# RWKV-6 mixing with expert layer: the sums mix + x on VectorE, constant products in TensorE's order, large transfers tied to TensorE's progress

**Trace summary.** The page is one execution under the profiler, slowest core; times in us unless marked ns, Lnnn a source line. Parts: engine busy times, 40 slices in busy tenths (PEclk is TensorE's granted clock), DMA queues, the critical chain, the costliest instruction groups (busy, mean ns, idle before and its releaser), DMA issues. The chain is left out here.

```text
span 1550.1 us, 40336 instructions
## 1 busy us (share of the span) xinstructions
PE 1218.1 (79%) x17494; PEld 894.9 (58%) x17494; DVE 1011.9 (65%) x2194; ACT 727.6 (47%) x1218; POOL 580.9 (37%) x447
## 2 busy tenths in 40 slices
PE   4788998899899899889989973220999999999800
PEld 1354665566466566556646662120888888988800
DVE  4555767676576676766866642775666667667468
ACT  1233455355355435535544632441657557566426
POOL 5212313322331331421323211204567667677322
PEclk7888989898898988998998965555999999999955
DMA  4102202211210220220221100703346456465385
GB/s 113 41 3 56 66 11 69 71 28 46 71 49 26 72 71 11 65 71 18 57 72 32 49 24 30 289 1 109 94 122 177 132 151 173 120 171 157 46 255 192
DMA packets 96033, 132.22 MB, mean 85 GB/s; under 512 B 12912, under 2 KB 75504, under 8 KB 95344
## 3 DMA queue, kind: packets, MB, share of 16 engines
q1 hardware_dynamic: 72432, 91.09, 19.8%
q0 software_dynamic: 14912, 30.16, 8.4%
q10 hardware_dynamic: 8512, 8.39, 1.6%
HBM read 77.43 MB, written 35.39 MB: 73 GB/s over the span
## 5 line engine op out<-in xcount | busy, mean ns | idle before, releaser
L608 POOL TENSOR_TENSOR mix<-mix,xT 128x1024 f32<-128x1024 f32 x80 | 173.1, 2177 | 391.1 <-DVE mix L831 391.1
L304 PEld LDWEIGHTS LV<-R,K 64*32 64x32 f32 x9728 | 109.7, 108 | 94.7 <-issue 47.9
L304 PE MATMUL LV<-R,K 64*32 64x32 f32 x9728 | 125.6, 203 | 40.7 <-issue 28.3
L831 DVE SCALAR_TENSOR_TENSOR mix<-FB,cols,xx 128x512 f32<-128x512 f32 x160 | 111.3, 745 | 56.9 <-PE FB L353 56.4
L1565 PE MATMUL YB<-w2h,hh 128*128 128x256 f32 x512 | 144.1, 281 | 0.0
L1565 PE MATMUL YB<-w2l,hh 128*128 128x256 f32 x512 | 142.8, 279 | 0.0
L1565 PE MATMUL YB<-w2h,hl 128*128 128x256 f32 x512 | 142.8, 279 | 0.0
L1346 POOL DMA_INDIRECT tmp_acc<-yg,tokadd x64 | 108.1, 1690 | 42.5 <-DVE yg L1472 23.6
L1331 POOL DMA_INDIRECT crow<-tmp_cum,idx x64 | 81.9, 1280 | 94.5 <-DVE idx L1423 75.3
L1454 DVE TENSOR_TENSOR hl<-hid,hh 128x512 fp32r<-128x512 f32 x128 | 86.0, 695 | 47.9 <-ACT hh L1402 47.7
L1339 POOL DMA_INDIRECT xg<-tmp_table,tok x64 | 85.3, 1333 | 77.1 <-DVE idx L1423 62.4
(11 more groups left out here) (242 smaller groups left out, 2916.9 us busy)
## 6 DMA issues: line engine op xcount, KB each, us to landing
fw<-in_fc1T SPq DMA_DIRECT2D x16, 1024.0 KB
fw<-in_fc2T SPq DMA_DIRECT2D x16, 1024.0 KB
tmp_table<-table SPq DMA_DIRECT2D x16, 544.0 KB, 5.7
tmp_acc<-zeros POOLq DMA_DIRECT2D x4, 2080.0 KB, 17.1
xT<-in_xT SPq DMA_DIRECT2D x16, 512.0 KB, 4.7
loras<-lora_h SPq DMA_DIRECT2D x128, 64.0 KB, 2.0
loras<-lora_l SPq DMA_DIRECT2D x128, 64.0 KB, 2.0
xtok<-in_x SPq DMA_DIRECT2D x16, 512.0 KB, 4.6
```

The lines of the kernel that those rows point to most:

```text
L304: ins = mm(LV[s0:s0 + w, par, o:o + w], k[i, hp, t0 + s0:t0 + s0 + w], r[i, hp, t0 + tt:t0 + tt + w], start=True, stop=True, tile_position ...
L608: me.did(g.tensor_tensor(mix[f][:, :, :], mix[f][:, :, :], xT[:, n % 2, :, 1:T + 1], ALU.add), "front", f"x{f}")
L831: me.did(v.scalar_tensor_tensor(mix[f][:, hp, :], bank[:, :], col(MAA[f], hp), xx[:, hp, :], ALU.add, ALU.mult), "front", f"m_{f}{hp}")
```

**Old kernel.**

| what | value |
|---|---|
| median of 3 runs | 1536.9 us (1533.17 to 1541.41) |
| the profiled execution's own time, and its span | 1551.89 us, 1550.1 us |
| TensorE busy, share of the span | 1218.1 us, 79% |
| VectorE, ScalarE, GpSimd busy | 1011.9, 727.6, 580.9 us |
| granted clock of TensorE, mean of the span | 0.862 |
| slices with clock 0.50 and TensorE fully busy | 492 to 500 us, again 552 to 556 us: one round is about 56 us |

**Computes.**

```python
# x: 16 x 512 x 256 (B, T, C); 4 heads of 64 channels
xx = concatenate([zeros_like(x[:, :1]), x[:, :-1]], axis=1) - x
lora = tanh((x + xx * maa_x) @ maa_w1).reshape(B, T, 5, 32)
mw, mk, mv, mr, mg = einsum('btfd,fdc->fbtc', lora, maa_w2)
xw = x + xx * (maa_w + mw)          # and xk, xv, xr, xg in the same way
r, k, v = xr @ Wr, xk @ Wk, xv @ Wv
g = tanh(xg @ gate_w1) @ gate_w2
wdec = exp(-exp(time_decay + tanh(xw @ decay_w1) @ decay_w2))
# per head, over T:  y = r (S + u k v);  S = wdec S + k v
y = wkv6(r, k, v, wdec, u)
x = layernorm(x + (groupnorm(y) * g) @ Wo)
x = layernorm(x + expert_ffn(x))    # 16 experts, each takes its best tokens
```

**Modification.** GpSimd's part of the front is removed; VectorE does each sum right after the two products of its mix. TensorE's order gets six pieces W a round: each waits until the next FB bank is free, and writes two products of 128x512 of the constant `w2s` into it, which nobody reads. The load of `xT` waits in addition for level 32 of the back two rounds earlier in count, the store of the normed rows for `k1` of a later front, and `xtok` is issued before the small transfers instead of after. The orders of TensorE, ScalarE, VectorE, GpSimd and SyncE are written anew.

```diff
-DVE_FRONT = [f"m_{f}{h}" for f in MIX_ORDER for h in range(HP)] + ["d", "a1", "r2", "k2", "w2"]
-POOL_FRONT = [f"x{f}" for f in MIX_ORDER]
+DVE_FRONT = [s for f in MIX_ORDER for s in (f"m_{f}0", f"m_{f}1", f"x{f}")] + ["d", "a1", "r2", "k2", "w2"]
...
-AHEAD = {"L": 2, "P": 2, "F": 1, "B": 0, "T": -1, "K": 2, "I": 2, "X": 0, "S": -1}
+AHEAD = {"L": 2, "P": 2, "F": 1, "B": 0, "T": -1, "K": 2, "I": 2, "X": 0, "S": -1, "W": 0}
 TURNS = {
-    "pe": "FFBFFFBFFTBTFFBTBFBTBFBFFBBBTBTLTLFTF",
-    "act": "TFFFTTFBBBFFBBFTTTTTFTLLFTFF",
-    "dve": "FFFTTBTBTBFBBTTBBBBTBBBTBTFPPFFFLTLT",
-    "pool": "FFFTTFTTF",
-    "sp": "IKXS",
+    "pe": "FBWFWWBWFWFBWFFBTFTFBTFBFTBFBFFBBTBLLTBTFTF",
+    "act": "FTFFTBTBBFFBBFFTTTTLTFFTLFTF",
+    "dve": "FFBFFBBFFTBTBTBTBFTFTBBTBBTBTBFPPFFLFFTLT",
+    "pool": "TTTT",
+    "sp": "IXKS",
 }
...
-    def take(self, me, job, n):
+    def free(self, me):
 
         if len(self.uses) >= len(self.banks):
             old, m = self.uses[-len(self.banks)]
             me.need(*self.reader[old], m)
-        self.of[job, n] = self.banks[len(self.uses) % len(self.banks)]
+        return self.banks[len(self.uses) % len(self.banks)]
+
+    def take(self, me, job, n):
+
+        self.of[job, n] = self.free(me)
...
-                me.need("pool", "front", "xw", n)
-                me.need("pool", "front", "xg", n)
+                me.need("dve", "front", "xw", n)
+                me.need("dve", "front", "xg", n)
...
-            rounds(TURNS["pe"], L=lora_of, F=front, B=back, T=tail)
+            def keep_clock(n):
+
+                for _ in range(TURNS["pe"].count("W")):
+                    bank = FB.free(me)
+                    for i in (0, 1):
+                        mm(bank[:, :], w2s[:, 2, 0:P], w2s[:, 2 * i:2 * i + 2, :].rearrange("p f n -> p (f n)"), start=True,
+                           stop=True)
+                    yield
+
+            rounds(TURNS["pe"], L=lora_of, F=front, B=back, T=tail, W=keep_clock)
...
             def xT_ahead(n):
                 if n:
+                    me.need("pe", "back", "l32", n - 2)
                     load_xT(n)
                 yield
...
                 me.need("dve", "tail", "probs", n)
+                if n + 3 < NB:
+                    me.need("pe", "front", "k1", n + 3)
                 sp.dma_start(io["table"][n * T:n * T + T, :].rearrange("(c p) d -> p c d", p=P), table[:, :, :])\
...
-            def front(n):
-                for f in MIX_ORDER:
-                    me.need("dve", "front", f"m_{f}1", n)
-                    me.arrived(xT_in, 16 * (n + 1))
-                    me.did(g.tensor_tensor(mix[f][:, :, :], mix[f][:, :, :], xT[:, n % 2, :, 1:T + 1], ALU.add),
-                           "front", f"x{f}")
-                    yield
...
                                                       ALU.add, ALU.mult), "front", f"m_{f}{hp}")
+                    yield
+                    me.need("dve", "front", f"m_{f}1", n)
+                    me.did(v.tensor_tensor(mix[f][:, :, :], mix[f][:, :, :], xT[:, n % 2, :, 1:T + 1], ALU.add), "front",
+                           f"x{f}")
                     yield
```

More of the change, by code:

```diff
@@ L270, in stage_a @@
                  ("pe", "front"): PE_FRONT, ("act", "front"): ACT_FRONT, ("dve", "front"): DVE_FRONT,
-                 ("pool", "front"): POOL_FRONT, ("pe", "back"): PE_BACK, ("act", "back"): ACT_BACK,
+                 ("pe", "back"): PE_BACK, ("act", "back"): ACT_BACK,
                  ("dve", "back"): DVE_BACK, ("pe", "tail"): PE_TAIL, ("act", "tail"): ACT_TAIL,
@@ L377, in front @@
                 yield
-                me.need("pool", "front", "xk", n)
+                me.need("dve", "front", "xk", n)
                 for hp in range(HP):
@@ L386, in front @@
                 yield
-                me.need("pool", "front", "xr", n)
+                me.need("dve", "front", "xr", n)
                 for hp in range(HP):
@@ L398, in front @@
                 yield
-                me.need("pool", "front", "xv", n)
+                me.need("dve", "front", "xv", n)
                 for j in range(2):
@@ L510, in load_xT @@
             def load_xT(n):
-                me.need("pool", "front", "xv", n - 2)
+                me.need("dve", "front", "xv", n - 2)
                 sp.dma_start(xT[:, n % 2, :, 1:T + 1], xT_dram[:, :, n * T:n * T + T]).then_inc(xT_in, 16)
@@ L624, in tail @@
                 yield
-            rounds(TURNS["pool"], F=front, T=tail)
+            rounds(TURNS["pool"], T=tail)
         @block.scalar
```

**Outcome.** The edit saved 2.7% of the run time.

The changed kernel takes 1502.6 us as the median (1490.2 to 1506.7); the kernel before took 1539.9 us beside it on the same chip. The ratio is 0.9733, 95% interval 0.969 to 0.978. Ratios here leave out executions that the chip disturbed, so they are not exactly the quotient of the medians.

The account below looks back on a forecast made before the run. TensorE was taken to bound the scan stage; per round, waits give 1 us, the clock 2 to 4, constants cost 1 to 2: about 2.5 us over 16 rounds, 40 us, hence 1496 us, range 1445 to 1545.

Parts of the forecast that it names:

- The price of the sums: Scan stage, VectorE: each of five sums a round costs 1.5 to 3.2 us there, adding 7.5 us a round to VectorE.
- TensorE bounds the stage: Scan stage, 150 to 950 us: TensorE, busy 716 of 800 us at mean clock 0.90, sets the time.
- the clock: TensorE's low-clock stretches in each round: constant products and new order lift them, winning 2 to 4 us a round.
- Shorter hand-overs: Mixes to TensorE: each hand-over some 0.7 us shorter, the 21.6 us of first-mix waits about halved, 1 us a round.
- Constants and tied transfers: TensorE's round: twelve constant products, 6 us, partly displace real work, costing 1 to 2 us a round; tied transfers unpriced.

**Why the prediction was right in its time and wrong in its account.**

**Main cause.** The gain comes from two parts of the change, the new order of the engines and the five sums on VectorE. A kernel with only these two, without the constant products and without the tied transfers, takes 0.9731 of the time before (interval 0.966 to 0.980), as the whole change does (0.9733). By the traces, one execution each, the first stage of that kernel ends 12 us later than the changed kernel's (923.0 and 911.2 us; before 963.6), and only the expert stages behind it, which the change does not touch, were 12 us shorter on its chip; so up to that much of the gain may be the tied transfers'. Alone the order gives 0.9878 and the sums in the old order 0.9925. The product of the two is 0.980; whether they help each other beyond that is within the intervals and stays open.

**How it works, by VectorE's account.** A round fell from 54.4 to 50.7 us. VectorE's busy time in it hardly changed (37.9 and 38.6 us) though it took over five sums of 1.22 us, 6.1 us in all; its idle time fell from 16.5 to 12.1 us. Some 0.75 us of the difference is that the traced execution of the kernel before was 12 us longer than its median. The busy time stayed because GpSimd's sums had been stretching VectorE's other instructions. In the kernel before, `xx` lasted 3.22 us and lasts 1.23 us with the sums gone from GpSimd; `yvar`, twice a round, 1.02 and 0.17 us; `R`, six times a round, 742 and 695 ns. That is 2.0 + 1.7 + 0.3 = 4.0 us a round given back. In the new order the sums on GpSimd would cost more: with the order alone, `R` lasts 1131 ns, `zT` 1443 instead of 682 ns and `xx` 3219 ns, 2.6 + 1.5 + 2.0 = 6.1 us a round, just what the sums cost on VectorE. That stretching costs time is shown by adding sums of constants to GpSimd in the changed kernel, which nobody waits for: VectorE's busy time rose by 5.7 us a round and the ratio from 0.9733 to 1.0054, although these sums were a larger dose than the original ones (195 us of GpSimd's time in 700, against 139).

**The Trainium skill on this.** The Trainium skill's page "SBUF — State Buffer", section "SBUF: two separate sides", says that VectorE and GpSimd share one pair of ports as "an **exclusive lock**, not a bandwidth split", and that a VectorE instruction with two SBUF inputs is kept out for the whole of a GpSimd instruction that reads SBUF, if that one started first. For the sums the traces agree: an `xx` that started 0.02 us behind a sum of 2.35 us lasted 3.41 us, on the mean `xx`, `R` and `zT` with two SBUF inputs grew (to 3219, 1131 and 1443 ns with the order alone), and the products of the mixes, which read one operand from PSUM, stayed at 741 to 745 ns in all ten kernels. For GpSimd's small powers the trace differs: by the profile's times `R` lasted 0.72 us in the middle of two `yrs` (128x8, 516.63 to 520.02 us in the kernel before), so not every GpSimd instruction that reads SBUF held it up.

**The price of the sums: the term that was mis-sized.** The prediction bounded a sum on VectorE by 1.5 to 3.2 us and added 7.5 us a round to VectorE. It is 1.22 us, and 0.7 us net a round after what is given back. The upper bound was `xx` at 3.2 us, taken as the price of such an instruction. It was the symptom: in the kernel before an instruction on 128x1024 lasted more than four times as long as `R` on 128x512 (753 ns), because GpSimd's sums held it up. The Trainium skill's page "VectorE: DVE Perf Modes", section on the TRN2 errata, gives (N+151)/0.96 ns for a float32 sum of two tensors, which is 1224 ns here as an estimate; the trace agrees with 1223.

**"TensorE bounds the stage": the step that failed.** The prediction took TensorE's 90% busy share and its stretches at the lower clock as what a round is made of, and expected 2 to 4 us a round from the clock. The clock did rise, from 0.92 to 0.98 in 150 to 850 us, as forecast, but the gain does not hang on it. The changed kernel without the constants has a clock of 0.95 and takes 0.970 of the time before. The order alone runs at 0.91, lower than before, and is faster (0.9878); the change with its sums on GpSimd runs at 0.98 and gains only 0.5%. From kernel to kernel time and clock go different ways. TensorE also has slack in the round. The twelve constant products keep it busy for 4.0 us a round (55.3 us in 700), and with them taken out or put in the time moves by nothing measurable: TensorE is idle for 2.9 us a round with them and 5.4 without, so 2.5 us of them fill idle time, and the rest is about what its other work gains at the higher clock.

What the clock is worth by itself is therefore not shown: the constants raise it and take TensorE's time at once, and the two may cancel. Within one kernel time and clock do go together. The kernel before, on one chip, took 1533.9 us where the clock of the whole span was 0.870 and 1556.1 us where it was 0.855; which of the two follows from the other no run tells.

**Shorter hand-overs.** The prediction gave 1 us a round to TensorE's waits for the mixes. They shrank from 21.6 us in total for the first mix to nothing that is listed, but that is TensorE's side; VectorE's side changed more. VectorE's own waits, for level products, mixes and logits, fell from 96.8 to 25.7 us in 700; that for the output product grew by 24 us. In the kernel before it waited 24.2 us for the mixes' products and 51.9 us for the level products; with the sums moved there in the old order, these two waits were 9.1 and 26.3 us. By these rows VectorE does the sums where it had stood idle.

**Constants and tied transfers.** The prediction put the constants at a cost of 1 to 2 us a round and did not price the ties. By the ratios neither can be told from nothing in the changed kernel (0.9733): the change without the constants takes 0.970, without the ties 0.9765 (0.968 to 0.985), without both 0.9731. For the constants the first stage agrees, it ends at 910.5 us without them and at 911.2 with them. For the ties it does not: without them it ends at 931.1 us, without both at 923.0. So the ties may be worth up to some 12 us, which is not settled.

**The total.** Forecast were 1496 us from a sum of 2.5 us over 16 rounds; measured 1502.6. That the size came out was luck: 2 to 4 us a round were put down to the clock, to which no run ties the gain, and the gain on VectorE's side, which was not in the sum, came to about as much.

**What stays open.** Which waits the new order removes was read from the trace and not tested one by one. With the sums on GpSimd, constants and ties seem to cost something (0.9954 with them, 0.9878 without; the intervals of 0.992 to 0.999 and 0.983 to 0.993 touch); why is open, and so are the worth of the ties and of the clock by itself.

**What to carry to other kernels.**

Before pricing work that moves to VectorE, compare equal shapes in VectorE's rows: an instruction that lasts two or three times as long as its kind may be held up by GpSimd, and then moving GpSimd's work to VectorE can be nearly free, as here, where sums of 6.1 us a round added 0.7 us to VectorE's busy time. A busy share of 90% on TensorE does not make it the bound in a round that several engines pass back and forth: look at how the round divides into busy and idle time of each engine, and test slack by adding or removing products that nobody reads. Do not read time from the granted clock alone: here kernels at 0.91 and 0.98 took 0.9878 and 0.9954 of the time before.

**What the runs showed of the hardware that was not expected.**

A sum on GpSimd can stretch even a tiny instruction of VectorE: `yvar`, 128x8 with a single SBUF tensor as input, lasted 1023 ns on the mean beside the sums and 172 ns without. In the kernel before one of them starts during a sum that ends at 516.52 us, and ends at 516.55:

```profile
514.17 2.35 POOL L608 TENSOR_TENSOR mix<-mix,xT 128x1024 f32<-128x1024 f32 x1 [0.70 <-DVE mix L831]
...
514.72 1.83 DVE L905 TENSOR_SCALAR yvar<-yssq 128x8 f32<-128x8 f32 x1
```

TensorE's clock fell in the kernel before at about 490 us although TensorE was busy in the whole of the 12 us ahead of that, in which many small products ran; so a busy row of TensorE is no sign that the clock stays up:

```profile
478.00:490.00 12.00, 12.00 (x235) 9.13 (x233) 10.33 (x30) 10.07 (x19) 4.02 (x3) 1.00 0.02 5
```

And twelve products of 128x512 a round raised the granted clock (0.95 without them, 0.98 with them) at no cost and no gain in time.
